# Writing out the batch loop and the query-tile loop of a decoder layer on one core

### What is the reference?

```python
def act_quant(x):
    scale = 127.0 / jnp.clip(jnp.max(jnp.abs(x), axis=-1, keepdims=True), EPS)
    return jnp.clip(jnp.round(x * scale), -128.0, 127.0) / scale
# bit_linear(x, W): x @ Wq.T, with W rounded to -s, 0, s; s = mean |W|

# attention, 16 heads of 32
xq = act_quant(x)
q, k, v = (act_quant(heads(bit_linear(xq, W))) for W in (Wq, Wk, Wv))
scores = jnp.einsum('bhtd,bhsd->bhts', q, k) * (1.0 / math.sqrt(D))
w = act_quant(jax.nn.softmax(scores, axis=-1))
y = act_quant(jnp.einsum('bhts,bhsd->bhtd', w, v))
y = act_quant(bit_linear(y.transpose(0, 2, 1, 3).reshape(B, T, C), Wp))

# WKV: a scan over positions, with k = the normed x and v = ctx
# FFN, 512 -> 1408 -> 512, weights -1, 0, 1 with a scale for each row
out = (silu((x @ gate_w.T) * gate_s) * ((x @ up_w.T) * up_s)) @ down_w.T * down_s

x = _layernorm(x + attention(x))
x = _layernorm(x + wkv(w, u, x, ctx))
x = _layernorm(x + ffn(x))
```

### What does the change do?

The eight loops on GpSimd, ScalarE, TensorE and VectorE and the one on the queue of SyncE become Python loops. Each engine's program holds every batch and every query tile in full, and batch number, tile number, addresses and awaited semaphore values are constants. The operations, their order on each engine and what they wait for stay.

```diff
-            with sp.Fori(1, B) as b:
+            for b in range(1, B):
...
 # attention(b), on pool, act, pe and dve alike
                 for i in range(2 * H):
                     slot(b, i)
-                with pe.Fori(2, NT) as t:
+                for t in range(2, NT):
                     for i in range(H):
                         slot(b, Unit(t, i))
...
 # the batches, on pool, act, pe and dve alike
             attention_inputs(0)
             attention(0)
             wkv(0)
-            with pe.Fori(1, B - 1) as b:
+            for b in range(1, B - 1):
                 attention_inputs(b)
                 attention(b)
                 wkv(b)
```

More of the change, by code:

```diff
@@ L399, in attention @@
                     slot(b, i)
-                with pool.Fori(2, NT) as t:
+                for t in range(2, NT):
                     for i in range(H):
@@ L513, in _ @@
             wkv(0)
-            with pool.Fori(1, B - 1) as b:
+            for b in range(1, B - 1):
                 attention_inputs(b)
@@ L629, in attention @@
                 a.preload_act_table(ACT.Exp)
-                with act.Fori(2, NT) as t:
+                for t in range(2, NT):
                     for i in range(H):
@@ L731, in _ @@
             wkv(0)
-            with act.Fori(1, B - 1) as b:
+            for b in range(1, B - 1):
                 attention_inputs(b)
@@ L1155, in attention @@
                 before_tiles = chain.passed()
-                with dve.Fori(2, NT) as t:
+                for t in range(2, NT):
                     chain.start(before_tiles + (t - 2) * PROJECT_STEPS)
@@ L1405, in _ @@
             per_batch = first - before_first + 2 * NT
-            with dve.Fori(1, B - 1) as b:
+            for b in range(1, B - 1):
                 chain.start(first + (b - 1) * per_batch)
```

### What did one profiled run look like?

One profiled execution on the slowest core, in us unless ns is written; L12 is line 12 of the kernel. 1 busy time (PEld: TensorE's weight loads), 2 busy tenths in 40 slices (PEclk: granted clock), 3 DMA queues, 4 the chain that ended last, 5 costly groups with the idle time before them and its releaser, 6 DMA issues.

```text
span 1035.0 us, 18358 instructions
## 1 busy us (share of the span) xinstructions
PE 647.6 (63%) x5416; PEld 358.9 (35%) x5416; DVE 740.0 (71%) x1451; ACT 560.7 (54%) x1179; POOL 539.8 (52%) x793
## 2 busy tenths in 40 slices
PE   1336777204776777844576776855477777845887
PEld 0113454102334444412233444423133445423333
DVE  6376987796558897696576887598485987698124
ACT  3166886423578776513378876532368876441330
POOL 5243766463457565644255665465156766474231
PEclk9675987656898889976798877976798977976898
DMA  8800000101000000102000000102000000000001
GB/s 231 190 1 1 2 2 0 41 0 41 1 1 2 2 1 1 41 10 75 1 1 1 2 2 1 39 3 72 10 1 1 3 1 1 1 0 21 21 1 41
DMA packets 11927, 22.42 MB, mean 22 GB/s; under 512 B 1088, under 2 KB 2496, under 8 KB 11840
## 3 DMA queue, kind: packets, MB, share of 16 engines
q1 hardware_dynamic: 7056, 12.86, 3.6%
q0 software_dynamic: 2480, 4.33, 2.4%
q10 hardware_dynamic: 2304, 4.20, 1.1%
HBM read 21.51 MB, written 4.19 MB: 25 GB/s over the span
## 4 chain that ended last, share of the span: by engine, by line
DVE 26%; issue 26%; PE 25%; POOL 13%; ACT 8%; DMA 1%; ACTq 1%; DVEq 1%; POOLq 0%; SPq 0%
PE bank L984 8%; DVE neg_max L1134 5%; PE turn_bank L855 4%; DVE wide L1141 4%; PE bank L921 2%; POOL wide L441 2%; PE turn_bank L860 2%; PE bank L998 2%; POOL arena L445 2%; PE score_bank L838 2%; DVE wide L1113 2%; DVE raw_max L1105 1%; POOL arena L451 1%; POOL wide L380 1%; ACT wide L608 1%
## 5 line engine op out<-in xcount | busy, mean ns | idle before, releaser
L608 ACT ACTIVATE wide<-score_bank,exp_bias,sc 128x512 f32<-128x512 f32 x256 | 199.6, 780 | 42.5 <-POOL exp_bias L387 31.2
L380 POOL TENSOR_SCALAR wide<-wide 128x512 f16<-128x512 f32 x256 | 163.0, 637 | 66.4 <-PE turn_bank L860 23.6
L1134 DVE TENSOR_REDUCE neg_max<-score_bank 128x1 f32<-128x512 f32 x256 | 173.1, 680 | 26.5 <-PE score_bank L838 25.7
L855 PE MATMUL turn_bank<-ident,wide 128*128 128x128 f16 x1024 | 121.7, 253 | 87.6 <-ACT rows L616 80.9
L855 PEld LDWEIGHTS turn_bank<-ident,wide 128*128 128x128 f16 x1024 | 76.8, 112 | 172.4 <-ACT rows L616 90.9
L1141 DVE TENSOR_SCALAR wide<-turn_bank 128x512 f16<-128x512 f16 x256 | 106.7, 417 | 33.9 <-PE turn_bank L860 31.8
L998 PE MATMUL bank<-dT,hT 128*128 128x512 f16 x352 | 84.7, 405 | 47.1 <-DVE o_tile L1376 37.2
L984 PE MATMUL bank<-x2T,gT 128*128 128x512 f16 x352 | 91.4, 407 | 10.3 <-ACT arena L668 4.3
L860 PE MATMUL turn_bank<-v_pair,wide 128*128 128x32 f16 x2048 | 96.5, 182 | 0.0
L493 POOL TENSOR_TENSOR hT<-o_tile,hT 128x512 f16<-128x512 f32 x44 | 51.5, 1171 | 78.2 <-ACT hT L727 78.2
L984 PE MATMUL bank<-x2T,uT 128*128 128x512 f16 x352 | 85.2, 386 | 7.1 <-DVE o_tile L1367 7.1
(11 more groups left out here) (163 smaller groups left out, 1449.7 us busy)
## 6 DMA issues: line engine op xcount, KB each, us to landing
x_in<-x SPq DMA_DIRECT2D x4, 1024.0 KB, 5.3
arena<-wT SPq DMA_DIRECT2D x4, 1024.0 KB, 10.8
vT<-ctxT SPq DMA_DIRECT2D x4, 1024.0 KB, 5.3
out<-o_tile ACTq DMA_DIRECT2D x16, 256.0 KB, 2.0
gT<-gateT POOLq DMA_DIRECT2D x1, 1408.0 KB, 10.4
uT<-upT POOLq DMA_DIRECT2D x1, 1408.0 KB, 19.0
dT<-downT POOLq DMA_DIRECT2D x1, 1408.0 KB, 30.2
ds<-down_s SPq DMA_DIRECT2D x1, 256.0 KB, 13.8
```

The lines of the kernel that those rows point to most:

```text
L380: g.tensor_scalar(w_int[:, k % 4, :], e_row[:, k % 2, :], QMAX, ROUND16, ALU.mult, ALU.add).then_inc(weights_rounded, 1)
L608: a.activation(e_row[:, k % 2, :], score_bank[:, k % 4, :], ACT.Exp, bias=exp_bias[:, k % 4:k % 4 + 1], scale=sc[:, at], accum_out=e_sum[: ...
L855: last = te.transpose(turn16[:, r, c * P:(c + 1) * P], w_int[:, k % 4, c * P:(c + 1) * P], ident16[:])
L1134: v.tensor_reduce(neg_max[:, k % 4:k % 4 + 1], score_bank[:, k % 4, :], AX.X, ALU.max, negate=True).then_inc(max_done, 1)
```

### How fast was the old version?

| | before |
|---|---|
| time, median of 3 runs | 1034.38 us (1033.9 to 1037.24) |
| span of the profiled execution | 1035.0 us |
| DVE (VectorE) busy | 740.0 us, 71% |
| PE (TensorE) busy | 647.6 us, 63% |
| ACT (ScalarE) busy | 560.7 us, 54% |
| POOL (GpSimd) busy | 539.8 us, 52% |
| chain of waits: DVE, "issue", PE, POOL, ACT | 26%, 26%, 25%, 13%, 8% |
| moved by the two instruction queues | 0.66 MB and 0.39 MB |

### What was predicted before the run?

The prediction took the chain of hand-offs between engines, not any one engine, as the limit. Batch 2's 7.0 us, batch 1's 3.1 and 1 us, and 3 us for batches 0 and 3 made 14 us: 1020 us, between 1010 and 1029.

### Faster or slower?

The edit saved 1.2% of the run time.

The kernel takes 1024.59 us (median of 4 runs, 1023.4 to 1025.82). The kernel before, beside it on the same chip, takes 1035.81 us. The ratio is 0.9879, interval 0.9843 to 0.9916; the quotient of the two medians is 0.9892. That is 11.2 us less, where 14 us were predicted.

A forecast was written before the change was run, and what follows sets the result against it.

The forecast's parts named there:

- the comparison inside the trace: Looped batch 2 against batch 3, the same code with a constant batch number: batch 2 should gain the 7.0 us difference.
- the jump back: Batch loop's return into batch 2, read up to the second tile's row maxima: claimed to cost some 3.8 us.
- registers in attention: Batch 2, from the second tile's row maxima to the first product of WKV: claimed to cost another 3.1 us.
- WKV itself: WKV stage, 55.47 us and 55.41 us into batches 2 and 3: registers claimed free there, so no gain.
- Registers and the loop entry: Batch 1: the same registers as batch 2, 3.1 us, and an estimated 1 us for entering the batch loop.
- the query-tile loops in batches 0 and 3: The 64 looped units of these two batches: claimed to cost 0.05 us each, 3 us.
- the longer program: Written-out code on all engines: more distinct instructions to fetch, claimed harmless because instruction-queue packets take only 0.3% of the DMA engines.
- Stalls of some 1 us: Rival: engines wait for instructions two or three times in each of four attention stretches, giving 1044 us; chance of slower 0.06.
- batch 3, never jumped back to, is the fastest: Argument from batch 3, written out in the kernel before, that fetching more distinct instructions would not slow it; no size given.

### Why was the prediction right in its time, and where its sum was off?

**The main cause.** The change took 11.2 us off 1035.8 us (ratio 0.9879, 0.9843 to 0.9916). The loops that cost this time are those of ScalarE and GpSimd. With the loops of these two engines alone written out, and those of VectorE, TensorE and SyncE kept, the kernel took 1023.10 us, ratio 0.9881 (0.9851 to 0.9912): the whole gain. ScalarE alone gave 0.9913, GpSimd alone 0.9962, VectorE and TensorE together 0.9966. These two engines are the ones that hand each unit of attention (one 128 x 512 block of scores) to each other, bias, exponential, rounding. Constants change two things there in batches 1 and 2. GpSimd starts its rounding 220 ns instead of 270 ns after the exponential ends. ScalarE's loads of the exp and silu tables no longer stand behind a wait: with only these two loads moved ahead in the looped kernel it took 1030.64 us, ratio 0.9936. How the total divides between the two is less sure. In the written-out kernel the load of the exp table alone was put back behind its wait, and the time did not rise (1023.74 us, ratio 0.9867).

**Right: the comparison inside the trace, by its sum.** The prediction set batch 2, the second turn of the batch loop, against batch 3, written out in the same kernel, and read 7.0 us from them. Batch 2 became 6.84 us shorter (242.28 to 235.44 us, from the first transposes of one WKV result to those of the next). The division of the 7.0 us was less good, and the errors cancelled: 3.8 us for the jump back and 3.1 us for registers in attention were forecast, and the same two stretches gave 2.2 us and 4.5 us. What the prediction called registers holds the late load of the exp table, 1.4 us of batch 2, which it did not see. That WKV itself would not gain was right (55.47 and 55.40 us into batch 2).

**Right in kind, too large: the jump back.** The prediction gave it 3.8 us. Up to batch 2's first Q, K, V tile it was 2.8 us (69.46 to 66.68 us). The other 1.0 us came from the yardstick: the stretch compared ends with the second tile, and from the first to the second tile batch 3 took 15.36 us before and 16.77 us after. Its mean granted clock there was 0.66 before and 0.61 after. With VectorE and TensorE alone written out the stretch over the jump was 66.66 us, with ScalarE and GpSimd alone written out 69.16 us, so it is VectorE's or TensorE's jump that counts. The kernel with ScalarE and GpSimd alone written out kept this jump and was as fast as the full change, so the 2.8 us cannot be found in the total.

**Too large: batch 1.** Registers and the loop entry were put at 4.1 us. It was 2.9 us, and the entry cost nothing (55.89 us before and 55.75 us after, up to the first Q, K, V tile).

**Wrong: the query-tile loops in batches 0 and 3.** This is the term of the sum that failed. The prediction spread the 3.1 us that batch 3 was faster in over 64 units, 0.05 us each, and charged the same for each looped unit of batches 0 and 3: 3 us. Measured were 1.0 us in batch 0 and -0.3 us in batch 3. In batch 0 the looped units gave nothing (46.38 us before, 46.62 us after). In batch 3 they became 1.15 us shorter (47.70 to 46.55 us, 36 ns a unit, with 23.9 us at 1.2 GHz in both), but the stretch between its first two tiles took that back. The kernel with only the batch loops written out had 47.07 us there, so at most half of the 1.15 us belongs to the query-tile loop. The cost was not even either. In batches 1 and 2 the first 32 units became 3.1 and 2.7 us shorter, of which 1.4 us each was the late load of the exp table and not a cost by unit at all. Units 32 to 63 became 0.1 and 1.2 us shorter. With only the batch loops written out the kernel took 1026.85 us, ratio 0.9889, so the query-tile loops add nothing that the times resolve once the batch number is a constant. Alone, with the batch loops kept, they gave 0.9932 (0.9907 to 0.9957), so it would be wrong to say that they are free. The two gains overlap.

**Right, with a wrong argument: the longer program costs nothing that shows.** The two instruction queues moved 1.01 MB after and 1.05 MB before. Stalls of some 1 us, two or three in each attention stretch, were named as the strongest way to a slower kernel. No stretch of attention grew by more than 0.9 us, and from the first unit to the last x1 tile every batch became shorter or stayed within 0.1 us. It was the jump back at which the instruction queues moved 10 packets, against 2 in the same window without it. The prediction also argued that batch 3, never jumped back to, is the fastest. It is not: batch 1, inside the loop, took 233.52 us before and batch 3 235.28 us. Batch 1 has a shorter start, 21.94 us up to its first Q, K, V tile against 25.62 us, most likely because no FFN work of an earlier batch is mixed into the WKV stage of batch 0. From that tile on it is the slower one, 211.58 us against 209.66 us.

**What stays open.** The full change should gain over the kernel with only ScalarE's and GpSimd's loops written out, since it also drops the jump, and it did not. In the profiled executions the full change lost 1.77 us in batch 3's stretch between its first two tiles (16.77 against 15.00 us), and 1.6 us in units 32 to 63 of batch 2 and again of batch 3, all at lower granted clocks. Putting the late load of the exp table back into the full change cost 1.4 and 1.7 us in the first 32 units and nothing in the total. A reading that fits, and that no run isolates, is that small gains and losses ahead of a stretch full of TensorE work shift where the granted clock falls and are partly given back. What decides where it falls was not tried. Nor was the silu load put back alone. Each such account by stretch rests on one profiled execution of a kernel.

### What carries over to other kernels?

In a loop, look at what the waits against registers do on the engines that pass short work to each other. A register instruction between a release and the work cost GpSimd 50 ns in the first 32 units of batches 1 and 2 here, each time, and a wait that became an instruction of its own pushed a table load behind itself. Asking for the tables ahead of the waits keeps the loops and gave half of the gain here (ratio 0.9936, where the full change gave 0.9879). Where one copy of a loop body is written out in the same kernel, compare it with the looped one stretch by stretch, and check the granted clock of both stretches before the difference is called the loop's. A saving read from one stretch may not be found in the total: the jump's 2.8 us were not.

### What did the runs show of the hardware?

- A jump back over a whole batch stopped VectorE, ScalarE, GpSimd and TensorE for 2.7 to 3.6 us each, while the instruction queues moved 10 packets in that window instead of 2. A jump back over the 16 units of a query tile stopped none of them for more than 0.26 us.
- The same work had two lengths, and they went with the granted clock. The stretch between batch 3's first two tiles took 14.9 to 15.4 us in the six traces with 9.6 to 10.5 us of it at 1.2 GHz, and 16.6 to 16.9 us in the five with 12.8 to 13.1 us at 1.2 GHz, whatever loops the kernel had.
- The exp table load took 1.28 us, and where a wait preceded it, the exponential followed at once (311.99, 1.28 us, then 313.29). With constants in the wait the load ran ahead of it, and the exponential started 2.14 us after the first row maximum instead of 3.50 us. The Trainium skill, "ScalarE: Activation LUTs", section "What ACT_TABLE_LOAD costs", gives about 1283 ns for the load, and the trace agrees. It adds a drain of about 1380 ns for each switch of sets, and the traces show none here: 0.01 us lie between load and exponential, and in the kernel after the load starts 0.02 us behind ScalarE's instruction before it.
- An idle engine in the chain of waits need not be the one that costs. ScalarE's 3.38 us stood in the chain, and writing out VectorE's and TensorE's loops alone brought the stretch over the jump from 69.46 to 66.66 us, with ScalarE's jump still there.
